# Where in a step ScalarE and VectorE do the w2 work, and when GpSimd builds the conv diagonals

### Which function is being tuned?

```python
xn = layernorm(x)
s = causal_linear_attention_with_decay(xn) * out_scale      # no softmax
def act_quant(x):                                           # per row, 8 bits
    scale = 127.0 / clip(max(abs(x), axis=-1), 1e-5)
    return clip(round(x * scale), -128, 127) / scale
def weight_quant(w):                                        # to -1, 0, 1
    scale = 1.0 / clip(mean(abs(w)), 1e-5)
    return clip(round(w * scale), -1, 1) / scale
h = act_quant(xn) @ weight_quant(w1).T
h = silu(depthwise_conv1d(h, conv_w, padding=1) + conv_b)   # along the sequence
g = silu(act_quant(h) @ weight_quant(w2).T)
out = x + s * g
```

### Which lines change?

On ScalarE the sums of w2 blocks (`sum_w2`) and their scalings (`scale_w(1, ...)`) are done at the end of their step in place of near its beginning. On VectorE the quantization of a w2 block (`quant_w(1, ...)`) is done at the end of its step; the eviction that waits for slots in ring buffer 2 waits for one block fewer. On GpSimd the loop that built all sixteen diagonals at step 8 of phase 0 becomes one diagonal at each step from 8 to 23, behind the step's left edge.

```diff
--- before.py
+++ after.py
@@ -704,7 +704,7 @@
             if p == 1 and m == 0:
                 v.wait_ge(S["ws2"], 7)
             if p == 2 and m in (0, 7):
-                v.wait_ge(S["w2q"], 16 if m else 11)
+                v.wait_ge(S["w2q"], 16 if m else 10)
             v.wait_ge(S["pf1"], 16 * p + m + 1)
             v.tensor_tensor(
                 out=ring[p % 3][:, 2 * m:2 * m + 2, 2:GT + 2],
@@ -841,9 +841,6 @@
                         quant_w(0, 1)
                     if m < 14:
                         quant_w(0, m + 2)
-                j = 16 * p + m - 22
-                if 0 <= j < 16:
-                    quant_w(1, W2_ORDER[j])
                 k0 = 16 * (p - 1) + m
                 i_q = p - 2 if m >= 7 else p - 3
                 k_q = (m - 7) % 16
@@ -901,6 +898,9 @@
                 if p == -1 and m == 15:
                     mean_w(0, psG, 1)
                     scale_col(0)
+                j = 16 * p + m - 22
+                if 0 <= j < 16:
+                    quant_w(1, W2_ORDER[j])
 
 
     def scalar_program(s):
@@ -1076,13 +1076,6 @@
                         scale_w(0, 1)
                     if m < 14:
                         scale_w(0, m + 2)
-                if 3 <= k < 3 + W2_PASS:
-                    sum_w2(k - 3)
-                if 14 <= k < 17:
-                    sum_w2(2 * k - 18)
-                    sum_w2(2 * k - 17)
-                if 0 <= k - 21 < 16:
-                    scale_w(1, W2_ORDER[k - 21])
                 if m in (0, 8) and 0 <= p - 3 < NG:
                     gates(p - 3, m // 8)
                 if has_e and m in (10, 12):
@@ -1123,6 +1116,13 @@
                         turned(e, m - 10)
                 if 0 <= p + 2 < NG and 10 <= m < 14:
                     norm(p + 2, 1 - (m - 10) // 2, (m - 10) % 2 == 1)
+                if 3 <= k < 3 + W2_PASS:
+                    sum_w2(k - 3)
+                if 14 <= k < 17:
+                    sum_w2(2 * k - 18)
+                    sum_w2(2 * k - 17)
+                if 0 <= k - 21 < 16:
+                    scale_w(1, W2_ORDER[k - 21])
 
 
     def gpsimd_program(gp):
@@ -1188,16 +1188,17 @@
                     right_edge(0)
                     gp.wait_ge(S["w1q"], 1 + W1_SLOT.index(8))
                     gp.wait_ge(S["ws2"], 5)
-                    for n in range(NP):
-                        j = DIAG.index(n)
-                        gp.tensor_tensor(
-                            out=diag[:, 6 * j:6 * j + 6, :],
-                            in0=eyef.unsqueeze(1).broadcast_to([128, 6, 128]),
-                            in1=convw[:, 6 * n:6 * n + 6].unsqueeze(2
-                                ).broadcast_to([128, 6, 128]),
-                            op=ALU.mult).then_inc(S["dg"], 1)
                 if 1 <= p <= NG and m % 2 == 1:
                     left_edge(p - 1, m // 2)
+                n = 16 * p + m - 8
+                if 0 <= n < NP:
+                    j = DIAG.index(n)
+                    gp.tensor_tensor(
+                        out=diag[:, 6 * j:6 * j + 6, :],
+                        in0=eyef.unsqueeze(1).broadcast_to([128, 6, 128]),
+                        in1=convw[:, 6 * n:6 * n + 6].unsqueeze(2
+                            ).broadcast_to([128, 6, 128]),
+                        op=ALU.mult).then_inc(S["dg"], 1)
                 if m == 7 and 0 <= p + 2 < NG:
                     newton(p + 2)
                 if p == 2 and m == 8:
```

### Where does the old version spend its time?

One profiled execution on the slowest core, in us unless ns is written; L12 is line 12 of the kernel. 1 busy time (PEld: TensorE's weight loads), 2 busy tenths in 40 slices (PEclk: granted clock), 3 DMA queues, 4 the chain that ended last, 5 costly groups with the idle time before them and its releaser, 6 DMA issues.

```text
span 1207.6 us, 24472 instructions; the slowest of 8 cores (1202.7 to 1207.6 us)
## 1 busy us (share of the span) xinstructions
PE 1077.6 (89%) x7878; PEld 753.3 (62%) x7910; DVE 968.1 (80%) x1714; ACT 763.8 (63%) x1251; POOL 152.6 (13%) x389
## 2 busy tenths in 40 slices
PE   1147677899999999999999999999999999999887
PEld 1035466676776777777676767777677676766333
DVE  3768667848889898989888888989898988878873
ACT  4456788666767667675757675767666675636630
POOL 0003820201102020202010110102020200000000
PEclk9998899899999999999999999999999999999999
DMA  8965826211211112121102121211212110011111
GB/s 281 337 226 198 277 101 214 88 36 36 71 36 50 58 36 71 36 71 36 51 21 71 36 71 36 71 36 36 71 36 71 36 36 25 12 36 49 57 65 58
DMA packets 20028, 97.90 MB, mean 81 GB/s; under 512 B 1984, under 2 KB 1984, under 8 KB 14400
## 3 DMA queue, kind: packets, MB, share of 16 engines
q1 hardware_dynamic: 19904, 96.35, 23.4%
HBM read 79.56 MB, written 16.78 MB: 80 GB/s over the span
## 4 chain that ended last, share of the span: by engine, by line
PE 77%; DVE 7%; DMA 4%; issue 4%; POOL 4%; ACT 2%; SPq 1%; DVEq 0%; POOLq 0%; ACTq 0%
PE psE L424 17%; PE psF L424 17%; PE psA L385 16%; PE psB L385 16%; PE psD L410 3%; PE psC L410 3%; DMA sb_raw<-w1r 3%; POOL sb_diag L1193 2%; DMA sb_raw<-w2r 1%; PE psG L471 1%; SPq L287 1%; PE psG L361 1%; PE psH L361 1%; DVE sb_h L775 1%; DVE sb_bst L612 1%
## 5 line engine op out<-in xcount | busy, mean ns | idle before, releaser
L424 PE MATMUL psE<-sb_w2q,sb_h 128*128 128x512 fp8e4 x1024 | 388.0, 379 | 12.3 <-ACT sb_g L1049 6.6
L424 PE MATMUL psF<-sb_w2q,sb_h 128*128 128x512 fp8e4 x1024 | 388.1, 379 | 0.0
L385 PE MATMUL psA<-sb_xqT,sb_w1q 128*128 128x256 bf16 x2048 | 251.9, 278 | 8.0 <-DVE sb_h L709 6.1
L385 PE MATMUL psB<-sb_xqT,sb_w1q 128*128 128x256 bf16 x2048 | 246.2, 274 | 11.6 <-DVE sb_h L709 11.6
L385 PEld LDWEIGHTS psA<-sb_xqT,sb_w1q 128*128 128x128 fp8e4 x2048 | 203.4, 100 | 59.0 <-issue 9.4
L385 PEld LDWEIGHTS psB<-sb_xqT,sb_w1q 128*128 128x128 fp8e4 x2048 | 200.4, 98 | 60.2 <-issue 13.6
L424 PEld LDWEIGHTS psE<-sb_w2q,sb_h 128*128 128x128 f16 x1024 | 100.1, 98 | 114.2 <-issue 17.6
L775 DVE TENSOR_TENSOR sb_h<-sb_h,sb_rb 128x1024 int16<-128x1024 f16 x128 | 156.3, 1221 | 8.5 <-ACT sb_rb L908 3.3
L424 PEld LDWEIGHTS psF<-sb_w2q,sb_h 128*128 128x128 f16 x1024 | 100.1, 98 | 96.8
L730 DVE SCALAR_TENSOR_TENSOR sb_yv<-sb_h,sb_small,sb_yv 128x256 f32<-128x256 f16 x252 | 122.0, 484 | 27.7 <-DVE sb_yv L726 1.8
L908 ACT ACTIVATE sb_yv<-sb_h,sb_small 128x256 f32<-128x256 f16 x252 | 136.1, 589 | 0.0
(11 more groups left out here) (137 smaller groups left out, 1234.3 us busy)
## 6 DMA issues: line engine op xcount, KB each, us to landing
sb_raw<-w2r SPq DMA_DIRECT2D x26, 1024.0 KB, 6.4
sb_xin<-x SPq DMA_DIRECT2D x16, 1024.0 KB, 5.3
sb_raw<-w1r SPq DMA_DIRECT2D x16, 1024.0 KB, 24.4
sb_xres<-x SPq DMA_DIRECT2D x32, 512.0 KB, 4.1
out<-sb_g SPq DMA_DIRECT2D x32, 512.0 KB, 2.9
sb_wide<-wide SPq DMA_DIRECT2D x1, 1536.0 KB, 14.5
sb_small<-small SPq DMA_DIRECT2D x1, 385.5 KB, 15.7
```

What stands on the lines that cost most here:

```text
L385: mm = t.matmul(out=psAB[m % 2][:, cc * 256:(cc + 1) * 256], lhsT=w1q[:, 2 * m + cc, dk, :], rhs=xqT[p % 2][:, dk, :], start=(dk == 0), st ...
L424: mm = t.matmul(out=bank[:, 0:512], lhsT=ring[i % 3][:, c, 2 + tl * 128: 130 + tl * 128], rhs=w2q[:, c, o:o + 512], start=(c == 0), stop=( ...
```

### What were the times without the change?

| | us |
|---|---|
| median of 3 runs | 1208.86 |
| lowest, highest | 1208.64, 1388.04 |
| profiled execution: its own time | 1209.13 |
| profiled execution: span of the slowest core (core 4) | 1207.6 |
| spans of the eight cores | 1202.7 to 1207.6 |
| mean granted clock of the cores | 0.986 to 0.988 |

### Faster or slower?

About level: a run takes 0.42% more time than it did.

| | before | after |
|---|---|---|
| median, us | 1209.27 (5 runs) | 1214.33 (5 runs) |
| ratio to before, 95% interval | | 1.0042 [1.0026, 1.0058] |
| profiled execution, its own time | 1209.13 | 1215.04 |
| span of its slowest core | 1207.6 | 1213.5 (core 5) |
| mean of its eight spans | 1205.6 | 1209.5 |

Five microseconds slower, outside the measurement's uncertainty and far inside 2%. One execution of before, of 1388.04 us, is left out of the comparison: executions of such a length are those in which a die ran at a lower clock (one of 1390.27 us at a granted clock of 0.82 to 0.83).

A forecast was written before the change was run, and what follows sets the result against it. The prediction took TensorE to bound the kernel from about 250 us (24.95 of 25.00 us busy). In the ramp before it, -1 + 1.9 + 2 + 1 - 3 = +1 us gave 1210 us, range 1204 to 1216.

The forecast's parts named there:

- only the start of the steady part counts: TensorE, full from about 250 us, is touched only through when that stretch starts, so the change counts only in the ramp.
- the sum moved behind the normalisation: ScalarE's 1.91 us sum, moved behind the normalisation waiting 2.99 us for GpSimd, makes the w1 scaling 1.9 us later.
- the loads held up by the sums: Loads waiting for ScalarE's sums are issued up to 4 us later into a queue with little slack: 0 to 2 us.
- the GpSimd half gains 1 us: Spreading the sixteen diagonals, eight still running at once, spares one slowed VectorE quantization, about 1 us gained.
- TensorE's wait for the first left edge: TensorE's 1.2 us wait goes but gains nothing, as ScalarE's copy behind the last w2 sum is needed next.
- the same swap: One group on, ScalarE's sum again comes behind the normalisation that waits for GpSimd, costing another 2 us.
- the reload loop: w2 reloads through scaling and quantization: same length, starts a step later, one step, about 3 us, done ahead.
- The way to the other side: Evictions no longer behind w2 quantization let TensorE run a step ahead in groups two and three: 6 us earlier, 1203 us.

### Why the range held and the reasons were half right

The main cause of the 5 us is order on engines that each run their own list in order, in two places. ScalarE's w2 sum of step 10 was moved behind a normalisation that waits for GpSimd, and that of step 11 behind the next normalisation (together 2 to 3 us). And the last diagonal was put on GpSimd ahead of the Newton steps that a later normalisation waits for, beside a VectorE maximum that it lengthens (about 2 us). With both repaired, these two sums back near the start of their steps and the last four diagonals, those of steps 20 to 23, all built at step 20, and all else as changed, the kernel took 1209.19 us, a ratio of 0.9994 [0.9984, 1.0003] to before; with the change whole the ratio was 1.0042.

The forecast was 1210 us, between 1204 and 1216, as a sum of +1 us. The measured 1214.33 us lies in that range, but the sum was 4 us short, and not all of its terms were right.

- That only the start of the steady part counts: right. TensorE is full from 250 us on in both kernels; in the profiled executions the second matmul starts 3.6 us later on the mean of the cores, and the mean span grows by 3.9 us.
- That the sum moved behind the normalisation delays the w1 scaling and so VectorE by 1.9 us: right to a tenth. VectorE's wait grew from 3.5 to 5.4 us on the mean of the cores, 1.5 us of that are left when the w1 quantization ends, and with only the sums put back the wait was 3.5 us again and the kernel took 1211.56 us (1.0017). With the sums of steps 10 and 11 alone put back it took 1211.64 us (1.0020). How the gain divides between those two was not tried, but only the first stands on ScalarE between the normalisation and the w1 scaling.
- That the loads held up by the sums cost 0 to 2 us more: at the low end. The last sum starts 1.9 us later, of which 1.5 are already there at the end of the w1 quantization. How much of the rest is the scatter of loads was not separated.
- That the GpSimd half gains 1 us, because one slowed w1 quantization is spared: this step failed, and its size is most of the error. The eight diagonals that still run at once take 15.39 us, until 133.55, so the last w1 quantization, at 132.33, is as slow as before (2.30 us); from the awaited w1 quantization to the end of the last it takes 11.1 us with the diagonals spread and 11.1 us with them in one piece. And the prediction followed the diagonals only to where they stop holding up the first left edge. It did not look at what GpSimd does next: the last diagonal, 1.47 us, now stands ahead of the Newton steps, for which a later normalisation of ScalarE waits. With all diagonals back in one piece the kernel took 1212.04 us (1.0021), with only the last one a step earlier 1212.81 (1.0026): where a gain of 1 us was forecast, the GpSimd half costs 2 to 2.5 us.
- That TensorE's wait for the first left edge goes and gains nothing: right. On core 5 the conv then starts at 146.67 us without a wait, and the next matmul waits 7.19 us for ScalarE's copy.
- That the same swap costs another 2 us one group on: not as it was said. There ScalarE waits only 0.66 us for GpSimd, 0.32 with the last diagonal a step earlier, and not at all with the diagonals in one piece or with both places repaired, since with the later quantization GpSimd is done earlier: with both places repaired its Newton steps start 20.5 us after the last sum in place of 21.8, and take 8.2 to 9.3 us in place of 10.1. With the diagonals in one piece, the later work shortens the way from the last sum to that normalisation by 1.7 us (30.4 us against 32.1 before) and lengthens the way from there to the second matmul by 2.0 (53.8 against 51.8).
- That the reload loop starts about a step later but has one step, 3 us, done ahead of it: right in kind, 3.5 us (from the last quantization to the second matmul 9.1 us before, 5.6 after). The two effects about cancel: the kernel with both places repaired keeps the later scalings and quantization and is no slower than before. With scalings and quantization alone put back the kernel took 1215.63 us (1.0052), no gain either, but there a quantization met the last diagonal (2.17 us in place of 1.29), so that run does not give their cost by itself.
- The way to the other side, evictions that let TensorE run ahead by 6 us, did not happen. Between 160 and 182 us TensorE's waits for evictions add up to 3.3 us after (core 5) and 3.2 before (core 4), and the last w2 quantization ended 7.2 us later.

VectorE's two lengthened instructions belong to the same failed step. A cast of 0.40 us took 1.09, and a maximum of two SBUF tensors of 0.68 us took 1.66, on all cores, when a diagonal was under way on GpSimd; with the diagonals out of the way they took 0.40 and 0.68. The Trainium skill, "SBUF — State Buffer", section "Who interferes with whom", states that a VectorE instruction in a two-port mode, which casts can enter, contends with GpSimd, that the one issued first holds the shared ports for its whole instruction while the other is blocked, and that a VectorE instruction with two SBUF inputs contends with a GpSimd instruction that reads SBUF. The trace agrees: the cast began 0.81 us before its diagonals ended and took 0.69 us longer, the maximum 1.11 us before and took 0.98 longer, while the eviction at 124.92, one of whose two inputs is in PSUM, took its usual 0.68 us beside the diagonals.

The last diagonal thus acts in two ways, and the traces say that they act together. Ahead of the Newton steps it delays GpSimd: with the diagonal a step earlier they start 1.9 us sooner after the last sum (21.1 against 23.1 us, mean of the cores). And the maximum that it lengthens delays ScalarE: its wait for that maximum is 1.52 us with the diagonal and 0.54 without, and it reaches the normalisation 1.5 us sooner after the last sum. As it waits only 0.66 us there for GpSimd, taking away the delay of the Newton steps alone would have gained at most that (an estimate from this wait); the gain needs both.

What stays open: no run took the two apart, nor the sums of steps 10 and 11. And the cost of the later quantization is known only as a net one, with what it gains on the way to the normalisation and loses behind it.

### What carries over to other kernels?

On an engine that runs its list in order, work that fills a wait costs nothing, and the same work behind the wait can be on the path (1.9 us of it here made VectorE's wait 1.9 us longer): before moving an instruction to the end of a step, look at what stands between its old and new place and how long that waits. When a batch is spread over steps, the last piece needs the most care: follow the engine's list to its next consumer, not only to the one that was being relieved. An idle stretch of the same engine some steps earlier (12 us on GpSimd here) took the piece at no cost. And look at what the other engines run beside it: a piece that fills idle time on its own engine can still lengthen theirs.

### What did the runs show of the hardware?

VectorE and GpSimd hold each other up by the instruction, not by a share: a cast and a maximum were lengthened by nearly what was left of the diagonal beside them (0.69 of 0.81 us, 0.98 of 1.11 us), while evictions from PSUM (0.68 us) and the statistics of the layernorm (1.29 us) took the same with and without a diagonal beside them.

It works the other way too, and there a tiny instruction pays most. The Newton steps are 14 dependent GpSimd instructions on 128 x 2 elements. Over half took about 0.2 us, the others 0.45 to 1.30 us, so that the whole sequence took 8.2 to 11.7 us. Over the eight cores of the eight kernels, from 88 to 245 us, there are 1227 long ones, and every one ends about 0.05 us behind the end of a VectorE instruction that reads SBUF alone: a quantization, a cast, or one with two large SBUF inputs. Two lines of the kernel before, core 4:

```profile
112.10 1.28 DVE L589 TENSOR_SCALAR sb_raw<-sb_raw,sb_cols 128x2048 int16<-128x2048 f32 x1
112.14 1.29 POOL L1141 TENSOR_SCALAR sb_cols<-sb_cols 128x2 f32<-128x2 f32 x1 [0.16 <-POOL sb_cols L1139]
```

Those that started in the midst of a VectorE instruction with an input in PSUM were all short (636 of 636). So the length of the chain is set by what VectorE runs beside it, which is a second way in which the order of VectorE's list reaches ScalarE's normalisation.
